# A two-layer adaLN and mixture-of-experts kernel: the first expert of layer two takes its rows from SBUF by one-hot products

## The edit

For expert 0 no gather is made. Its position in the list of each token is kept as a number (`posf`), DVE compares it with 0 to 255 into one-hot matrices (`pick`), and TensorE multiplies the rows, which are still in SBUF (`row`), with them (`select_first`); the product is `xgT` of expert 0 before ScalarE's copy. Its gate values are split into three bf16 parts on GpSimd and come out of the same product that finds its slots (`gate0`). The slots of expert 1 are now searched first (`ORDER`), and the searches are spread between the products. GpSimd gathers for experts 1 to 5 ahead of the first scatter. The results `y1` have a place of their own for each expert, and the plane sums are taken at other points (`TAKEN_AT`).

```diff
--- before.py
+++ after.py
@@ -40,6 +40,7 @@
 CAP = 256
 NH = CAP // P
 ROW = C + E
+GATE_PARTS = 3
 PLANES = 6
 
 NJ = P // E
@@ -218,6 +219,7 @@
         iota_t = y0[:, NC:2 * NC].rearrange("p c d -> p (c d)")
         spread1h = [w2_sb[:, 2 * T:3 * T], w2_sb[:, 3 * T:4 * T],
                     y0[:, 2 * NC:3 * NC].rearrange("p c d -> p (c d)"), hT[:].rearrange("p r f -> p (r f)")]
+        pick1h = [spread1h[2 + c // 4][:, CAP * (c % 4):CAP * (c % 4) + CAP] for c in range(NC)]
         idx1f = sb("idx1f", [P, (E - PLANES) * NH])
         part = [(w1_sb, w2_sb)[e // 4][:, T * (e % 4):T * (e % 4) + T] for e in range(PLANES)]
         x1 = c_tok
@@ -254,20 +256,23 @@
         pg_ = sb("pg_", [P, NC, E])
         past = sb("past", [P, NC, E])
         posi = sb("posi", [P, NC * E], I16)
+        posf = sb("posf", [P, NC])
+        gate3 = sb("gate3", [P, GATE_PARTS, NC], BF16)
+        left = sb("left", [P, GATE_PARTS - 1, NC])
+        gate0 = sb("gate0", [P, NH])
         half = sb("half", [P, NC * E], I16)
         loc1 = sb("loc1", [P, E, NC], I16)
 
         one1 = slot1h[:].rearrange("p s i -> p (s i)").rearrange("p (r s c) -> p r s c", r=2, c=NC)
         hlf1h = sb("hlf1h", [P, NC * E, NH], BF16)
-        hlfv = sb("hlfv", [P, NC, E, 2, NH], BF16)
+        hlfv = sb("hlfv", [P, NC, E, 2 + GATE_PARTS, NH], BF16)
         idx1 = sb("idx1", [P, E * NH], I32)
         xg = sb("xg", [P, E * NH, ROW])
         xsT = xg[:].rearrange("p i r -> p (i r)")[:, 0:NB * P]
         xgT = sb("xgT", [P, 2, CAP])
         h1T = sb("h1T", [P, 2, NF, CAP])
         yb = sb("yb", [P, 2, NH, C])
-        Y1_RING = NC // NH
-        y1 = x_sb[:].rearrange("p (r h) c -> p r h c", h=NH)
+        y1 = w1_now[:].rearrange("p r f -> p (r f)")[:, 0:E * NH * C].rearrange("p (e h c) -> p e h c", h=NH, c=C)
 
 
         in_first, in_xT, in_const, in_second, in_w1, in_w2, in_x, in_cw = (sem(n) for n in (
@@ -307,6 +312,7 @@
         enough_ready, counted, tau_ready, tau_spread, gteq_ready, prefix1, onehot1, slots1, idx1_ready = (sem(n) for n in (
             "enough_ready", "counted", "tau_ready", "tau_spread", "gteq_ready", "prefix1", "onehot1", "slots1", "idx1_ready"))
 
+        posf_ready, pick_ready, parted, gate_ready = (sem(n) for n in ("posf_ready", "pick_ready", "parted", "gate_ready"))
         first_tau, rest_ready, below_ready, signs_counted = (sem(n) for n in (
             "first_tau", "rest_ready", "below_ready", "signs_counted"))
         gathered1 = [sem(f"gathered1_{e}") for e in range(E)]
@@ -319,8 +325,10 @@
         iota_ready, spread_ready, summed = sem("iota_ready"), sem("spread_ready"), sem("summed")
 
         W1_EARLY, W2_EARLY = 5, 4
-        AHEAD = 4
-        GATHERS_AHEAD = 5
+        GATHERS_AHEAD = 6
+        TAKEN_AT = {4: 0, 6: 1, 7: 2}
+
+        ORDER = [1, 0, *range(2, E)]
 
         block = ctx.enter_context(nc.Block())
 
@@ -424,7 +432,7 @@
                       allow_small_or_imprecise_dtypes=True).then_inc(iota_ready, 1)
 
             def gather1(e):
-                pool.wait_ge(idx1_ready, e + 1)
+                pool.wait_ge(idx1_ready, ORDER.index(e) + 1)
                 for h in range(NH):
                     i = e * NH + h
                     pool.indirect_dma_start(out=xg[:, i], out_offset=None, in_=rows1,
@@ -434,14 +442,26 @@
                 for h in range(NH):
                     pool.wait_ge(y1_kept, NH * e + h + 1)
                     i = e * NH + h
-                    pool.indirect_dma_start(out=plane[e], out_offset=rows_at(idx1, i), in_=y1[:, e % Y1_RING, h],
+                    pool.indirect_dma_start(out=plane[e], out_offset=rows_at(idx1, i), in_=y1[:, e, h],
                                             in_offset=None).then_inc(added[e], 16)
+
+            pool.wait_ge(sc_ready, 2)
+            pool.tensor_copy(gate3[:, 0], sc[:, :, 0]).then_inc(parted, 1)
+            for i in range(1, GATE_PARTS):
+                pool.wait_ge(parted, 2 * i - 1)
+                whole = sc[:, :, 0] if i == 1 else left[:, i - 2]
+                pool.tensor_tensor(left[:, i - 1], whole, gate3[:, i - 1], ALU.subtract).then_inc(parted, 1)
+                pool.wait_ge(parted, 2 * i)
+                pool.tensor_copy(gate3[:, i], left[:, i - 1]).then_inc(parted, 1)
 
             pool.wait_ge(hlf1h_ready, 1)
             pool.tensor_tensor(hlfv[:, :, :, 1], hlf1h[:].rearrange("p (c e) h -> p c e h", e=E),
                                const("cval").unsqueeze(2).unsqueeze(3).to_broadcast([P, NC, E, NH]), ALU.mult).then_inc(hlfv_ready[1], 1)
+            pool.wait_ge(parted, 2 * GATE_PARTS - 1)
+            pool.tensor_tensor(hlfv[:, :, 0, 2:], hlf1h[:].rearrange("p (c e) h -> p c e h", e=E)[:, :, 0].unsqueeze(2).to_broadcast([P, NC, GATE_PARTS, NH]),
+                               gate3[:].rearrange("p g c -> p c g").unsqueeze(3).to_broadcast([P, NC, GATE_PARTS, NH]), ALU.mult).then_inc(gate_ready, 1)
             pool.wait_ge(rows1_written, 16)
-            for e in range(GATHERS_AHEAD):
+            for e in range(1, GATHERS_AHEAD):
                 gather1(e)
             pool.wait_ge(zeroed, 16 * PLANES)
             for e in range(PLANES):
@@ -657,14 +677,26 @@
                 pe.matmul(bank[3][:, d * E:NC * E], ones[:], gteq[:, 1, 0:(NC - d) * E], start=False, stop=False)
             pe.matmul(bank[3][:, 0:NC * E], tri[:], gteq[:, 1], start=False, stop=True).then_inc(prefix1, 1)
 
-            def find_slots(e):
-                pe.wait_ge(onehot1, e + 1)
-                if e:
-                    pe.wait_ge(idx1_ready, e)
+            def find_slots(n):
+                e = ORDER[n]
+                parts = 2
+                pe.wait_ge(onehot1, n + 1)
+                if n:
+                    pe.wait_ge(idx1_ready, n)
+                if e == 0:
+                    parts = 2 + GATE_PARTS
+                    pe.wait_ge(gate_ready, 1)
                 for c in range(NC):
-                    mm = pe.matmul(bank[1][:, 0:2 * NH], one1[:, e % 2, :, c],
-                                   hlfv[:, c, e].rearrange("p v h -> p (v h)"), start=(c == 0), stop=(c == NC - 1))
+                    mm = pe.matmul(bank[1][:, 0:parts * NH], one1[:, n % 2, :, c],
+                                   hlfv[:, c, e, 0:parts].rearrange("p v h -> p (v h)"), start=(c == 0), stop=(c == NC - 1))
                 mm.then_inc(slots1, 1)
+
+            def select_first():
+                pe.wait_ge(row_ready, NC)
+                for c in range(NC):
+                    pe.wait_ge(pick_ready, c + 1)
+                    mm = pe.matmul(bank[0][:, 0:CAP], row[:, c, 0:C], pick1h[c], start=(c == 0), stop=(c == NC - 1))
+                mm.then_inc(xg_turned, 1)
 
             def turn_xg(e):
                 pe.wait_ge(gathered1[e], 16 * NH)
@@ -703,7 +735,7 @@
                     pe.wait_ge(y1_kept, NH * e + h + 1)
                     for c in range(NC):
                         mm = pe.matmul(bank[(1, 5)[c // 4]][:, P * (c % 4):P * (c % 4) + P], spread1h[n][:, P * c:P * c + P],
-                                       y1[:, e % Y1_RING, h], start=(n == 0 and c % 4 == 0), stop=(n == (E - PLANES) * NH - 1 and c % 4 == 3))
+                                       y1[:, e, h], start=(n == 0 and c % 4 == 0), stop=(n == (E - PLANES) * NH - 1 and c % 4 == 3))
                         if n == (E - PLANES) * NH - 1 and c % 4 == 3:
                             mm.then_inc(summed, 1)
 
@@ -711,28 +743,27 @@
             keep_warm(bank[7], 6)
             for hlfv_part in hlfv_ready:
                 pe.wait_ge(hlfv_part, 1)
-            for e in range(AHEAD):
-                find_slots(e)
-                keep_warm(bank[7], 3)
-
-
-
-            turn_xg(0)
+            find_slots(0)
+            select_first()
+            find_slots(1)
             up1(0, 0)
-            find_slots(AHEAD)
+            find_slots(2)
             up1(0, 1)
-            find_slots(AHEAD + 1)
+            find_slots(3)
+            down_e(0)
             turn_xg(1)
-            find_slots(AHEAD + 2)
-            down_e(0)
+            find_slots(4)
             up1(1, 0)
+            find_slots(5)
             turn_xg(2)
             up1(1, 1)
-            find_slots(AHEAD + 3)
+            find_slots(6)
             for e in range(2, E):
                 if e + 1 < E:
                     turn_xg(e + 1)
                 up1(e, 0)
+                if e == 2:
+                    find_slots(E - 1)
                 down_e(e - 1)
                 up1(e, 1)
                 if e > PLANES:
@@ -1127,22 +1158,30 @@
             link(v.tensor_tensor(pg_[:], bank[2][:, 0:NC * E].rearrange("p (c e) -> p c e", e=E), gt, ALU.mult))
             v.tensor_tensor(pg_[:], pg_[:], past[:], ALU.add)
             link(v.tensor_tensor(pe_[:], bank[3][:, 0:NC * E].rearrange("p (c e) -> p c e", e=E), at, ALU.mult))
+            v.tensor_tensor(posf[:], pg_[:, :, 0], pe_[:, :, 0], ALU.add).then_inc(posf_ready, 1)
```

(46 more changed lines are left out.)

## The program it belongs to

```python
def _L1_ffn_ref(x, Wg, W1, b1, W2, b2):
    B, L, H, E, FF, C = (4, 256, 128, 8, 512, 2)
    b, l, h = x.shape
    e = Wg.shape[1]
    n = b * l
    k = min(max(int(n * C / e), 1), n)
    xt = x.reshape(n, h)
    S = jax.nn.sigmoid(xt @ Wg).T
    G, I = jax.lax.top_k(S, k)
    ex = xt[I]
    hid = jax.nn.gelu(jnp.einsum('ekh,ehf->ekf', ex, W1) + b1[:, None, :], approximate=False)
    out = (jnp.einsum('ekf,efh->ekh', hid, W2) + b2[:, None, :]) * G[..., None]
    new_x = jnp.zeros_like(xt).at[I.reshape(-1)].add(out.reshape(-1, h))
    return new_x.reshape(b, l, h)
...
x = x + _L0_ffn_ref(_L0_cond_ref(x, cond_8, ...), ...)
x = x + _L1_ffn_ref(_L1_cond_ref(x, cond_8, ...), ...)
```

## Where the time went without the edit

| what | value |
|---|---|
| median of 3 runs | 166.79 us (166.16 to 169.25) |
| the profiled execution, device time | 167.25 us |
| its span in the profile | 165.5 us |
| TensorE matmul busy | 144.0 us (87%) |
| VectorE busy | 89.5 us (54%) |
| ScalarE busy | 77.9 us (47%) |
| GpSimd busy | 63.8 us (39%) |
| granted TensorE clock, all 40 slices | 9 in tenths (90% or more) |

### Profiler output for the unedited kernel

How to read it: one execution, slowest core, us unless ns; L and a number is a source line. 1 busy time by engine, 2 the same in 40 slices (tenths; PEclk the granted TensorE clock), 3 DMA queues, 4 the chain that set the end, 5 groups by cost and what they waited for, 6 DMA issues and landing times.

```text
span 165.5 us, 3479 instructions
## 1 busy us (share of the span) xinstructions
PE 144.0 (87%) x1076; PEld 117.2 (71%) x1076; DVE 89.5 (54%) x301; ACT 77.9 (47%) x232; POOL 63.8 (39%) x67
## 2 busy tenths in 40 slices
PE   7999949799997999998999767668889987699991
PEld 3857428699996999953799642234679866598990
DVE  0389483336544556353698877654351395536182
ACT  1688317667765756600577754600327443434100
POOL 0000277444377454553100000016777777873000
PEclk9999999999999999999999999999999999999999
DMA  5995116999987981115308931001212256624724
GB/s 169 359 398 170 28 50 190 400 388 393 385 273 253 256 276 62 36 48 152 103 0 340 399 125 38 0 2 38 51 34 69 64 159 180 176 66 144 200 54 127
DMA packets 20595, 27.52 MB, mean 166 GB/s; under 512 B 2082, under 2 KB 14754, under 8 KB 20194
## 3 DMA queue, kind: packets, MB, share of 16 engines
q1 hardware_dynamic: 17570, 22.78, 40.7%
q0 software_dynamic: 1920, 4.00, 7.9%
q10 hardware_dynamic: 1088, 0.52, 1.1%
HBM read 20.71 MB, written 6.59 MB: 165 GB/s over the span
## 4 chain that ended last, share of the span: by engine, by line
PE 47%; DMA 15%; POOL 13%; DVE 11%; issue 7%; ACT 4%; DVEq 0%; POOLq 0%; ACTq 0%
PE bank L548 8%; PE bank L558 8%; DMA xs<-rows,gidx 7%; PE bank L705 4%; POOL xg L430 4%; PE bank L695 4%; POOL plane L437 4%; PE bank L460 3%; POOL xs L404 3%; PE bank L685 3%; PE bank L594 3%; DMA rows<-c_tok 3%; PE bank L665 3%; DMA xg<-rows,idx 2%; PE bank L603 2%
## 5 line engine op out<-in xcount | busy, mean ns | idle before, releaser
L782 ACT ACTIVATE hT<-bank,w_now 128x128 f32<-128x128 f32 x92 | 26.3, 370 | 13.1 <-PE bank L548 13.1
L460 PE MATMUL bank<-ones 128*128 128x512 bf16 x113 | 28.8, 394 | 1.1 <-DVE ones L904 1.1
L404 POOL DMA_INDIRECT xs<-rows,gidx x16 | 15.6, 972 | 29.0 <-DMA rows<-c_tok 19.4
L558 PE MATMUL bank<-w_sb,hT 128*128 (+1 forms) x184 | 24.6, 276 | 0.6 <-ACT hT L782 0.6
L548 PE MATMUL bank<-xg,w_now 128*128 (+1 forms) x184 | 24.6, 277 | 0.0
L558 PEld LDWEIGHTS bank<-w_sb,hT 128*128 128x128 f32 x184 | 22.4, 192 | 1.0 <-ACT hT L782 0.5
L548 PEld LDWEIGHTS bank<-xg,w_now 128*128 128x128 f32 x184 | 22.4, 192 | 0.6 <-issue 0.5
L869 ACT ACTIVATE h1T<-bank,c_sb 128x256 f32<-128x256 f32 x32 | 13.4, 470 | 19.0 <-PE bank L685 19.0
L409 POOL DMA_INDIRECT picked<-y,sidx x16 | 15.4, 962 | 13.3 <-DVE y L1010 12.1
L430 POOL DMA_INDIRECT xg<-rows,idx x16 | 17.2, 1074 | 6.3 <-issue 3.7
L460 PEld LDWEIGHTS bank<-ones 128*128 128x128 bf16 x113 | 10.8, 104 | 11.0 <-issue 1.1
(11 more groups left out here) (192 smaller groups left out, 210.0 us busy)
## 6 DMA issues: line engine op xcount, KB each, us to landing
v_sb<-in_v SPq DMA_DIRECT2D x16, 256.0 KB
cw_sb<-in_cond_w SPq DMA_DIRECT2D x8, 386.5 KB
plane<-y SPq DMA_DIRECT2D x6, 512.0 KB, 5.3
w_sb<-plane SPq DMA_DIRECT2D x6, 512.0 KB, 4.2
w_sb<-in_w SPq DMA_DIRECT2D x2, 1024.0 KB, 8.4
w_sb<-in_w SPq DMA_DIRECT2D x1, 1290.0 KB, 7.5
w_sb<-in_w SPq DMA_DIRECT2D x1, 774.0 KB, 4.6
rows<-row SPq DMA_DIRECT2D x1, 544.0 KB, 3.4
```

The costliest lines, as they stand in the source:

```text
L404: pool.indirect_dma_start(out=xs[:, b % RING], out_offset=None, in_=rows0, in_offset=rows_at(gidx, b)).then_inc(gathered[b % RING], 16)
L460: pe.matmul(out_bank[:], ones[:], ones[:].unsqueeze(1).to_broadcast([P, 4, P]), start=True, stop=True)
L558: mm = pe.matmul(bank[6 + j % 2][:, 0:C], hT[:, j % 2, P * f:P * f + P], w2_sb[:, bass.ds(e * (NF * C) + f * C, C)], start=(f == 0), stop= ...
L782: ins = act.activation(hT[:, j % 2, P * f:P * f + P], bank[2 + j % 2][:, P * f:P * f + P], ACT.Relu, bias=w1_now[:, j % WB_RING, F + f:F + ...
```

## On the chip

The changed kernel took 165.47 us in the median of 39 runs, the kernel before 166.70 us in as many. The profiled execution took 164.81 us, with a span of 163.0 us.

A forecast was written before the change was run, and what follows sets the result against it. The prediction took PE to bound layer two's first half and gathers its second. Expert 7 turned 4.7 us earlier, less 2.5 us for late plane additions, gave 2.2 us less: 164.6 us, likely 162.4 to 167.0.

The forecast's parts named there:

- an earlier last gather: Layer two, GpSimd: last gather issued near 136 us instead of 140.83, so PE turns expert 7 4.7 us earlier, near 140.1.
- plane additions left for the end: DVE after the last expert's scores: four planes instead of two are added before the final additions, costing 2.48 us more.
- the two removed gathers: Expert 0's gathers on POOL: their removal leaves 18 transfers up to the last gather instead of 20, 1.3 us apart.
- the one-hot products: PE, expert 0's rows: eight 128x256 products, taken as about twice the 1.13 us of four, begun at about 111.4 us.
- The give-back: End of DVE's work: part of the 4.7 us gain is lost to later plane additions, 2.48 us.
- start of the first up product: PE, first expert: starts near 114.1 us instead of 117.25, 3.1 us earlier.
- the delay of GpSimd's second group: POOL's transfers in layer two: one group starts 1.5 us later under the change.
- the transfers of before: POOL's indirect transfers up to the last gather: counted as 20 in the kernel before, 18 after the change.
- the forecast of 136 us: POOL, layer two: the last gather is issued near 136 us instead of 140.83 and lands about 4 us later.
- The forecast's way to end slower: Last gather still lands near 144.8 us, colliding with plane reads; the four additions alone remain: about 169.2 us.

## Looking back

### Why the prediction was right, and where its terms were off

The forecast was 164.6 us, 2.2 us less; measured were 1.7 us less (ratio 0.9899, 0.9876 to 0.9923). In the stage that the change touches, the traces show 1.45 us less. The prediction was right in direction and in build: a gain through an earlier last gather, less a loss through plane additions left for the end. Its range, 162.4 to 167.0, also held the time of before, so that the range was met says little; its terms say more.

**Main cause, shown.** Before, GpSimd's row of indirect transfers, 1.3 us each, set when the last expert could begin. The change brings the start of the last gather from 31.38 to 27.45 us after slot finding begins, because it is now the 18th transfer and was the 22nd. Expert 7 is turned (transposed on TensorE for its products) 3.98 us earlier. TensorE had stood idle 0.80, 0.98 and 1.31 us before the turns of experts 5 to 7; now only the weight load of the last one waits, 0.45 us. With two useless gathers put back behind that of expert 5, TensorE was as early as in the changed kernel at expert 4, yet expert 7 was turned 2.55 us later and the kernel was 0.8% slower than before (1.0078, 1.0037 to 1.0118).

**Both parts are needed.** The prediction put the gain down to the two removed gathers. But only two of the four transfers fewer are these; the other two are the scatter of expert 2, which now stands behind the last gather. With the one-hot products alone the last gather started 32.02 us after slot finding begins, later than before (31.38): GpSimd stood idle for slots found late and for scatter data not yet there. With the gathers moved ahead alone it started at 28.79, and with both at 27.45. On top of the moved gathers the one-hot products are worth 1.3 us at the turn of expert 7 (32.71 to 31.40). Not all of that is GpSimd's: in the last experts TensorE needs 3.9 us from one turn to the next (127.91, 131.81, 135.72 us), and at this pace it would by itself have reached the turn of expert 7 at about 32.0 us with the gathers moved alone, and at 31.2 in the changed kernel. So about 0.6 of the 1.3 us need TensorE's earlier start too, and gathers earlier still would gain only about 0.2 us more. This is an estimate from the rows; no run has the fewer transfers without the earlier start.

**The give-back, 2.48 us predicted, 2.53 measured.** Four plane additions of 1.24 us stand behind the last scores instead of two. Without the additions of planes 2 to 5 both final additions waited for TensorE, and the second ended 17.73 us after the turn of expert 7 instead of 20.11. With plane 2 alone added one expert earlier the final additions started 0.98 us sooner; then the read of plane 5 is what VectorE waits for. Alone, the moved gathers come to nothing in this stage: 2.67 us gained at expert 7, and an end 0.17 us earlier.

**Mis-sized: the one-hot products.** The prediction took them for about twice the 1.13 us of a row of four records, and its start of the first up product leaves 2.1 us for them. But a float32 product leaves two records, so that the row was two products, not four; eight products leave 16 records. They ran from 110.20 to 113.90 us, 3.7 us. The first up product came 1.87 us earlier, not 3.1, and expert 4 was turned 0.84 us earlier, not 2.

**Mis-sized: the delay of GpSimd's second group.** The forecast had GpSimd's gather for expert 2 start 1.5 us later than back to back. It came 7.97 us after slot finding begins, and GpSimd stood idle 2.54 us before it where 0.30 is the usual: 2.24 us later. These 0.74 us match the missing gain at expert 7, 3.98 us instead of 4.7. The slots of expert 2 are found behind the one-hot products, so it fits that these took 1.6 us more than forecast.

**Miscounted: the transfers of before.** The last gather was the 22nd transfer before, not the 20th. This did no harm, because the forecast of 136 us follows from the 18 of the changed kernel, which was right: 112.34 + 17 x 1.3 + 1.5 is 135.9. Two transfers fewer, less the 1.5 us, would have given 1.1 us, not the 4.8 of the forecast. That the trace shows 135.89 is luck: its slot finding begins 1.01 us earlier than in the trace of before. On the clock of the trace of before, the start is 136.9 us and the turn of expert 7 is 140.85, where 140.1 was forecast.

**The forecast's way to end slower** (the last gather still landing at its old time, because it collides with plane reads) didn't come about: TensorE used it 3.95 us after its start, as soon as before (140.83 to 144.83, 4.00 us). The Trainium skill's page DMA: Bandwidth & Descriptors gives, under Anatomy of one DMA, about 2.0 us plus bytes / 436e3 for a transfer issued by GpSimd; for 128 rows of 544 bytes that is an estimate of 2.2 us. The changed kernel's gathers took 2.5 to 3.3 us from issue to landing with a median of 2.6 (this view counts from the issue, not from the start of POOL's instruction), more than the page's fit.

### What to carry to other kernels

Count the transfers that stand in front of the last one that matters, and check that the engine which issues them really runs them back to back: a removed transfer is worth its time only if no wait for data fills the gap. When gathers move ahead of scatters, all that hangs on the scatters moves back; look for where their results are consumed, and put that work into the idle time before the last scores (in the changed kernel VectorE stood idle from 148.63 to 152.28 us) rather than behind them. And before a row of a trace is used as a price, find out how many records one product leaves.

### What the runs showed of the hardware

In two of the six traces with the one-hot products, the granted clock of TensorE fell to half for about 3 to 4 us while these products ran: windows of 1 us show 0.50 from 111 to 113 us in the one where GpSimd gathers expert 0's rows again behind expert 1's, and 0.50 from 112 to 115 us in the one without late plane additions. TensorE was fully busy in those windows; before these products and one slot search it had stood idle for 1.49 us, waiting for GpSimd. In the first of the two the products ran from 109.30 to 114.69 us (5.4 us), in the changed kernel from 110.20 to 113.90 (3.7 us); in both traces with the fall the first up product came 7.61 us after slot finding begins instead of 5.93, 1.7 us later. In the other four traces the same idle time of 1.5 us came before the same products, and the clock stayed at full. The Trainium skill's page TensorE: Matmul & The Clock Gate, Part 1, gives the clock gate two rates, 1.2 and 2.4 GHz. The windows above agree: 0.50 and 1.00, with values between only where the clock changes inside a window. The same part of that page says that one kernel switched at different points from run to run at its start; these traces show such a difference between executions in the middle of a kernel. What makes this execution fall and that one not stays open.

It may be common. Of the changed kernel's 39 runs, 23 have a mean granted clock of 0.970 to 0.983 and take 166.16 us in the median, and 16 have 0.988 to 0.993 and take 164.58. The gap is 0.01 in the clock and 1.6 us; one such fall loses 1.7 of 165 us, which is 0.01 too. That the clock of those 23 fell at the one-hot products is not shown, since only profiled executions show the place. Executions of the kernel before also have mean clocks down to 0.966, and no trace shows where. A fall is as large as the gain of the change, and a reason to read the gain from traces with a full clock there.
